# Gelu's half of the hidden product apart, table loads ahead, PSUM as VectorE's second input, and the order of work laid out anew

### What is the reference?

```python
def _silu(x): ...
def reference(...):
    x = L0_attn_x                                   # 32 x 256 x 128
    mod = (_silu(L0_c) @ L0_wmod).reshape(32, 6, 1, -1)
    sa, ca, ga, sb, cb, gb = ...                    # six vectors of each batch; |ga|, |gb| at least 0.25
    h = _layernorm(x, axis=-1) * (1 + ca) + sa
    x = x + ga * _L0_attn_ref(h, ...)
    h = _layernorm(x, axis=-1) * (1 + cb) + sb
    return x + gb * _L0_ffn_ref(h, ...)

def _L0_attn_ref(x, ...):                           # D, H, NSEG = 128, 16, 8
    long_out = _mha(x, lt_w_in, lt_b_in, lt_w_out, lt_b_out, H)
    seg = jnp.argmax(x @ protos.T, axis=-1)
    same = seg[:, :, None] == seg[:, None, :]
    short_out = _mha(x, st_w_in, st_b_in, st_w_out, st_b_out, H, mask=same)
    ...                                             # a token alone in its segment keeps x
    return jnp.concatenate([long_out, short_out], axis=-1) @ fus_w.T + fus_b

def _layer(x, wqkv, qs, ksc, wo, lg, lb, w1, b1, w2, b2):   # twice; 8 heads of 64, HID = 341
    h = shift_token(x)
    q, k, v = jnp.split(h @ wqkv, 3, axis=-1)
    ...
    q = l2norm(q) * qs
    k = l2norm(k) * ksc
    q, k = rotary_xpos(q, k)                        # q*cos*scale + rotate_half(q)*sin*scale
    o = local_attention(q, k, v)                    # windows of 64, each with the one before it
    x = x + o @ wo
    h = shift_token(x)
    mu, var = h.mean(-1, keepdims=True), h.var(-1, keepdims=True)
    h = (h - mu) / jnp.sqrt(var + 1e-05) * lg + lb
    a, g = jnp.split(h @ w1 + b1, 2, axis=-1)
    return x + (a * jax.nn.gelu(g, approximate=False)) @ w2 + b2
```

### What does the change do?

- The hidden product, one step of six matmuls into three banks, becomes two steps of three matmuls into two banks each: Gelu's half first, then the half that it gates. Gelu waits for the first alone.
- ScalarE's table is loaded before the waits of the first step that needs another table, where before the Gelu table was loaded at Gelu and the other one straight after it.
- In the norm, the product with the variance and, for the first norm, the next one are written to PSUM, so that the second input of each last step comes from there or the first one does, with one SBUF input beside it. The cosine product of q is written in place over its PSUM bank, and the q sum reads it there; the bank is held until that sum.
- The transposed attention weights overlap in the bank by 64 columns, so that 320 columns are copied where it was 384; the first value product has 192 columns where it had 256.
- The reciprocal root of the first layer norm moves from ScalarE (and three small VectorE steps) to GpSimd, as a power of -0.5; the choice of the segment has one VectorE step fewer in depth.
- The planner counts table loads, TensorE's changes of tile shape and other durations, and all of `WHEN` is new.

```diff
-                op("rot_sin", *vj, on="pool", us=1.5, after=[("qkv_copy", *vj)], opens=[("rot2", "ROT2", *vj)], closes=[("QS", *vj)])
-                op("rot_cos", *vj, on="dve", us=0.67, after=[("qkv_copy", *vj)], opens=[("rot1", "ROT1", *vj)], closes=[("QKV", *vj)])
+                op("rot_sin", *vj, on="pool", us=1.7, after=[("qkv_copy", *vj)], opens=[("rot2", "ROT2", *vj)], closes=[("QS", *vj)])
+                op("rot_cos", *vj, on="dve", us=0.61, after=[("qkv_copy", *vj)], opens=[("rot1", "ROT1", *vj)] if j > 1 else [],
+                   closes=[("QKV", *vj)] if j > 1 else [])
...
-            op("rot_sum", *vj, on="dve", us=0.6 if j < 2 else 1.33,
-               after=[("rot_sin", *vj), ("rot_cos", *vj)] + ([("rnorm_step", *v)] if j > 1 else []), closes=[("ROT2", *vj)])
+            op("rot_sum", *vj, on="dve", us=0.61 if j < 2 else 1.35,
+               after=[("rot_sin", *vj), ("rot_cos", *vj)] + ([("rnorm_step", *v)] if j > 1 else []),
+               opens=[("rot1", "ROT1", *vj)] if j < 2 else [], closes=[("ROT2", *vj)] + ([("QKV", *vj)] if j < 2 else []))
...
-        op("ga", *v, on="pe", us=2.76, lag=0.2, after=[("f_h", b, 1 + l)],
-           opens=[("bank", "GA", *v, t) for t in range(HCH)] + [("gat", "GAT", *v), ("gel", "GELS", *v)], closes=[("HF", b, 1 + l)])
-        op("ga_gelu", *v, on="act", us=3.7, after=[("ga", *v)])
+        op("gg", *v, on="pe", us=1.38, lag=0.2, after=[("f_h", b, 1 + l)], opens=[("bank", "GG", *v, i) for i in range(2)],
+           closes=[("HF", b, 1 + l)])
+        op("ga", *v, on="pe", us=1.38, lag=0.2, after=[("f_h", b, 1 + l)], opens=[("bank", "GA", *v, i) for i in range(2)],
+           closes=[("HF", b, 1 + l)])
+        op("ga_gelu", *v, on="act", us=1.12, after=[("gg", *v)], opens=[("gel", "GELS", *v)], closes=[("GG", *v, i) for i in range(2)])
         for t in range(HCH):
-            op("ga_gate", *v, t, on="dve", us=0.395, after=[("ga_gelu", *v)] + ([("ga_gate", *v, t - 1)] if t else []), closes=[("GA", *v, t), *([("GELS", *v)] if t == HCH - 1 else [])])
+            op("ga_gate", *v, t, on="dve", us=0.395, after=[("ga_gelu", *v), ("ga", *v)] + ([("ga_gate", *v, t - 1)] if t else []),
+               opens=[] if t else [("gat", "GAT", *v)], closes=[[], [("GA", *v, 0)], [("GA", *v, 1), ("GELS", *v)]][t])
...
+            if on == "pe" and TILES.get(n[0]) != tile:
+                start = max(start, free[on] + DRAIN_US)
+            if on == "act" and TABLES.get(n[0], tables) != tables:
+                start = max(start, free[on] + TABLE_US)
...
+        if on == "pe":
+            us, first_us = PRODUCT_US[n[0]]
+            us = CLOCK * (us + (first_us if TILES.get(n[0]) != tile or start > free[on] + 0.03 else 0))
+            tile = TILES.get(n[0])
+        elif on == "act":
+            tables = TABLES.get(n[0], tables)
...
-HOP_US = 0.06
+HOP_US = 0.08
+TABLE_US = 1.283
+
+
+TILES = {"s": "64x128", "st": "64x128", "ls": "64x128", "pv": "128x32", "lo": "128x64"}
+DRAIN_US = 0.094
+CLOCK = 1.1
+PRODUCT_US = {
+    "xnt": (0.436, 0.055), "qk": (0.862, 0.1), "v": (0.865, 0.1), "logit": (0.38, 0.07), "oht": (0.22, 0), "sing": (0.11, 0),
+    "s": (0.228, 0), "mturn": (0.12, 0), "st": (0.228, 0), "pv": (0.86, 0.05), "oq": (0.436, 0.055), "ont": (0.436, 0.057),
+    "proj": (0.43, 0.1), "fus": (0.862, 0.1), "f_mean": (0.431, 0.1), "f_var": (0.431, 0.1), "qkv": (0.86, 0.1),
+    "turn": (0.436, 0.055), "ls": (0.553, 0.1), "lt": (0.327, 0.055), "lo": (0.523, 0.05), "wo": (1.726, 0.1),
+    "gg": (1.28, 0.1), "ga": (1.28, 0.1), "w2": (1.3, 0.1), "out": (0.22, 0.055)}
+TABLES = {"ga_gelu": "gelu", "st_exp": "exp", "f_rstd": "exp", "rnorm": "exp", "ls_exp": "exp"}
...
-PERIOD_US = 115.2741
+PERIOD_US = 87.3199
...
-    "stats": {(): 166.85},
-    "rstd": {(): 179.16},
...
+    "stats": {(): 102.071},
+    "xrstd": {(): 111.571},
+    "norm": {(): 132.826},
...
+            def xrstd(b):
+                settle("xrstd", b)
+                pool.wait_ge(*done("stats", b))
+                if b >= 1:
+                    pool.wait_ge(*done("norm", b - 1))
+                pool.tensor_scalar(xve[:], xmv[:, :, 1], LN_EPS, None, ALU.add).then_inc(pow_step, 1)
+                pool.wait_ge(pow_step, POWS[("xrstd", b)])
+                pool.tensor_tensor(xrs[:], xve[:], minus_half[:, :].broadcast_to([P, NT]), ALU.pow).then_inc(end("xrstd", b), 1)
...
-                act.activation(PTs[:, slot("PTS", b, l, h)], bank("LT", b, l, h)[:, 0:3 * P], ACT.Copy).then_inc(end("lt_copy", b, l, h), 1)
+                act.activation(PTs[:, slot("PTS", b, l, h)], bank("LT", b, l, h)[:, 0:2 * P + WIN], ACT.Copy).then_inc(end("lt_copy", b, l, h), 1)
...
             def ga_gelu(b, l):
-                act.wait_ge(*done("ga", b, l))
-                last = turn_of("ga_gelu", b, l)
-                if last:
-                    for t in range(HCH):
-                        act.wait_ge(*done("ga_gate", *GELUS[last - 1], t))
+                for sm, n in freed("GELS", b, l):
+                    act.wait_ge(sm, n)
+                act.wait_ge(*done("gg", b, l))
                 for t in range(HCH):
                     m = HSZ[t]
-                    ins = act.activation(gel[0:m, t, :], bank("GA", b, l, t)[0:m, 0:S], ACT.Gelu, bias=cv(f"b1g{l}{t}")[0:m, :])
+                    ins = act.activation(gel[0:m, slot("GELS", b, l), t, :], bank("GG", b, l, t // 2)[0:m, S * (t % 2):S * (t % 2) + S],
+                                         ACT.Gelu, bias=cv(f"b1g{l}{t}")[0:m, :])
                 ins.then_inc(end("ga_gelu", b, l), 1)
-                act.preload_act_table_set(EXP_TABLES)
...
+            def table(name):
+                return "gelu_and_others" if name == "ga_gelu" else EXP_TABLES if name in ("st_exp", "f_rstd", "rnorm", "ls_exp") else None
+
+            steps = {"h": h_, "xb": xb_, "oht_copy": oht_copy, "qk_copy": qk_copy, "st_exp": st_exp, "pv_copy": pv_copy, "f_sq": f_sq,
+                     "f_rstd": f_rstd, "qkv_copy": qkv_copy, "rnorm": rnorm, "turn_copy": turn_copy, "ls_exp": ls_exp,
+                     "lt_copy": lt_copy, "lo_copy": lo_copy, "ga_gelu": ga_gelu, "out_copy": out_copy}
+            loaded = EXP_TABLES
+            for _, n in PLAN:
+                if n[0] in steps:
+                    if table(n[0]) not in (None, loaded):
+                        loaded = table(n[0])
+                        act.preload_act_table_set(loaded)
+                    steps[n[0]](*n[1:])
...
+                for t in range(NT):
+                    dve.scalar_tensor_tensor(out=lwt[:, t, :], in0=lg[:, t, :], scalar=lmax[:, t:t + 1], in1=rev[:, t, :],
+                                             op0=ALU.is_ge, op1=ALU.mult).then_inc(hot_step, 1)
...
             def f_h(b, n):
                 s, i = slot("NF", b, n), HSTEPS[b, n]
-                xc, ln = xcF[:, s], lnF[:, s]
+                xc, mean, var = xcF[:, s], half("MEAN", b, n), half("VAR", b, n)
                 dve.wait_ge(*done("f_rstd", b, n))
-                dve.tensor_tensor(xc, half("MEAN", b, n), rsF[:, s], ALU.mult).then_inc(f_h_step, 1)
-                dve.scalar_tensor_tensor(out=ln, in0=half("VAR", b, n), scalar=LN_EPS, in1=sqF[:, s],
-                                         op0=ALU.add, op1=ALU.mult).then_inc(f_h_step, 1)
+                dve.tensor_tensor(xc, mean, rsF[:, s], ALU.mult).then_inc(f_h_step, 1)
+                dve.scalar_tensor_tensor(out=var, in0=var, scalar=LN_EPS, in1=sqF[:, s], op0=ALU.add, op1=ALU.mult)\
+                    .then_inc(f_h_step, 1)
                 dve.wait_ge(f_h_step, i + 2)
                 if n:
                     for sm, m in freed("HF", b, n):
                         dve.wait_ge(sm, m)
-                    dve.scalar_tensor_tensor(out=hF[:, slot("HF", b, n)], in0=ln, scalar=-3.0, in1=xc, op0=ALU.add, op1=ALU.mult)\
+                    dve.scalar_tensor_tensor(out=hF[:, slot("HF", b, n)], in0=var, scalar=-3.0, in1=xc, op0=ALU.add, op1=ALU.mult)\
                         .then_inc(end("f_h", b, n), 1)
                     return
-                dve.scalar_tensor_tensor(out=xc, in0=ln, scalar=-3.0, in1=xc, op0=ALU.add, op1=ALU.mult).then_inc(f_h_step, 1)
+                dve.scalar_tensor_tensor(out=mean, in0=var, scalar=-3.0, in1=xc, op0=ALU.add, op1=ALU.mult).then_inc(f_h_step, 1)
                 dve.wait_ge(f_h_step, i + 3)
-                dve.tensor_scalar(yT[:, b % NF], xc, mods[:, b, 4:5], mods[:, b, 3:4], ALU.mult, ALU.add).then_inc(end("f_h", b, n), 1)
+                dve.tensor_scalar(yT[:, b % NF], mean, mods[:, b, 4:5], mods[:, b, 3:4], ALU.mult, ALU.add).then_inc(end("f_h", b, n), 1)
...
             def rot_cos(b, l, j):
+                q = bank("QKV", b, l, j).rearrange("p (h d) -> p h d", h=FH)
                 dve.wait_ge(*done("qkv_copy", b, l, j))
-                for sm, n in freed("ROT1", b, l, j):
+                for sm, n in freed("ROT1", b, l, j) if j > 1 else []:
                     dve.wait_ge(sm, n)
```

(93 more changed lines are left out.)

247 lines of the change are left out of this document (92 added, 155 removed), and 18 rows, old and new, of the table WHEN.

### What does the profiler show before the change?

The page is one execution under the profiler, slowest core; times in us unless marked ns, Lnnn a source line. Parts: engine busy times, 40 slices in busy tenths (PEclk is TensorE's granted clock), DMA queues, the critical chain, the costliest instruction groups (busy, mean ns, idle before and its releaser), DMA issues.

```text
span 3182.6 us, 62699 instructions
## 1 busy us (share of the span) xinstructions
PE 2648.7 (83%) x19213; PEld 1539.7 (48%) x19213; DVE 2218.5 (70%) x6133; ACT 2256.2 (71%) x5571; POOL 1118.6 (35%) x2060
## 2 busy tenths in 40 slices
PE   2688888888888888888888888888888888888876
PEld 2354455444445445545545445544445545445543
DVE  3566677777778877667777667876667776667753
ACT  0477777777777777777777777777777777777773
POOL 1133333343334334333333333433333333333331
PEclk7799999999999999999999999999999999999997
DMA  3111000111100011110011110011110011100000
GB/s 101 35 34 36 26 27 21 36 36 36 33 28 27 23 36 37 36 31 27 20 32 36 36 31 27 20 31 37 36 31 28 18 34 36 36 30 23 20 3 2
DMA packets 97415, 98.29 MB, mean 31 GB/s; under 512 B 7428, under 2 KB 83652, under 8 KB 96964
## 3 DMA queue, kind: packets, MB, share of 16 engines
q1 hardware_dynamic: 97092, 94.29, 9.5%
HBM read 59.62 MB, written 29.36 MB: 28 GB/s over the span
## 4 chain that ended last, share of the span: by engine, by line
PE 42%; ACT 21%; DVE 18%; issue 13%; POOL 2%; DMA 1%; SPq 1%; DVEq 0%; ACTq 0%; POOLq 0%
PE banks L1387 4%; PE banks L1420 4%; PE banks L1436 4%; PE banks L1447 3%; PE banks L1470 3%; ACT PT L823 3%; PE banks L1459 3%; PE banks L1299 3%; PE banks L1332 3%; PE banks L1410 3%; PE banks L1319 3%; DVE negm L1050 2%; PE banks L1412 2%; DVE rot L1144 2%; ACT gel L903 2%
## 5 line engine op out<-in xcount | busy, mean ns | idle before, releaser
L729 POOL TENSOR_SCALAR Pr<-Pr,rsum 128x128 f32<-128x128 f32 (+1 forms) x1024 | 395.3, 402 | 1073.8 <-DVE rsum L1175 1073.1
L1050 DVE TENSOR_REDUCE negm<-banks 128x4 f32<-128x1024 f32 x512 | 620.3, 1218 | 54.7 <-PE banks L1299 51.8
L823 ACT ACTIVATE PT<-banks 128x1024 f32<-128x1024 f32 x512 | 513.7, 1027 | 155.5 <-PE banks L1319 154.3
L761 POOL TENSOR_TENSOR rot<-qs,rope 128x256 f32<-128x256 f32 x512 | 390.9, 797 | 136.5 <-ACT qs L854 133.8
L1387 PE MATMUL banks<-fqkv,sh 128*128 128x512 f32 x768 | 377.8, 615 | 13.6 <-DVE rot L1144 8.8
L879 ACT ACTIVATE Pr<-Sm,nmx 128x128 f32<-128x128 f32 x512 | 203.8, 398 | 246.7 <-DVE nmx L1169 240.5
L1420 PE MATMUL banks<-con,Pr 128*128 128x128 f32 x1536 | 275.8, 289 | 40.3 <-POOL Pr L729 33.3
L748 POOL COPY sh<-yT 64x256 f32<-64x256 f32 x128 | 50.2, 393 | 731.2 <-DVE yT L1196 404.5
L1332 PE MATMUL banks<-PT,vaug 128*32 128x256 f32 x4096 | 288.7, 401 | 7.7 <-ACT PT L823 6.7
L1299 PE MATMUL banks<-KA,QA 56*128 56x256 bf16 x2048 | 214.7, 292 | 91.2 <-DMA KA<-scratch 28.4
L1319 PE MATMUL banks<-QA,KA 58*128 58x256 bf16 x2048 | 201.2, 282 | 88.4 <-ACT PT L823 62.4
(11 more groups left out here) (181 smaller groups left out, 5407.1 us busy)
## 6 DMA issues: line engine op xcount, KB each, us to landing
scratch<-parts SPq DMA_DIRECT2D x64, 384.0 KB, 2.8
QA<-scratch SPq DMA_DIRECT2D x128, 96.0 KB
KA<-scratch SPq DMA_DIRECT2D x128, 96.0 KB
QA<-scratch SPq DMA_DIRECT2D x128, 64.0 KB
KA<-scratch SPq DMA_DIRECT2D x128, 64.0 KB
xt<-x_dram SPq DMA_DIRECT2D x32, 128.0 KB, 2.8
QA<-scratch SPq DMA_DIRECT2D x128, 32.0 KB
KA<-scratch SPq DMA_DIRECT2D x128, 32.0 KB
```

Source lines behind the costliest of these rows:

```text
L729: ins = pool.tensor_scalar(v, v, rsum[:, s, t:t + 1], 1.0, ALU.mult, ALU.mult)
L761: ins = pool.tensor_tensor(r[:, :, hf * z:hf * z + hf], q[:, :, hf * (1 - z):hf * (1 - z) + hf], sn[:, :, hf * z:hf * z + hf].broadcast_to ...
L823: act.activation(PT[:, slot("P", b, p)], pair("ST", b, p), ACT.Exp).then_inc(end("st_exp", b, p), 1)
L1050: dve.tensor_reduce(negm[:, :, :, p], pair("S", b, p), AX.X, ALU.max, negate=True).then_inc(end("s_max", b, p), 1)
```

### How fast was the old version?

| | before |
|---|---|
| time, median of 3 | 3179.76 us (3176.21 to 3193.84) |
| profiled execution, its own time | 3184.37 us |
| its span | 3182.6 us |
| granted TensorE clock, mean | 0.94 of full speed |
| ScalarE busy | 2256.2 us (71%) |
| GpSimd busy | 1118.6 us (35%) |

### What was expected?

No engine alone but a chain of waits across engines, 95.6 us a period, was taken as the bound. Terms of 5.2 us, cut to 4.1, times 31 periods give 127 us: 3180 falls to 3053 us, range 2940 to 3150.

### What happened to the run time?

The edit saved 7.1% of the run time.

| | before | after |
|---|---|---|
| time, median of 3 | 3179.76 us | 2959.06 us (2954.83 to 2959.26) |
| ratio to before | 1 | 0.9291, 95% interval 0.9246 to 0.9337 |
| span of the profiled execution | 3182.6 us | 2957.3 us |
| granted TensorE clock, mean | 0.94 | 0.978 |
| PE busy, the same 19213 matmuls | 2648.7 us | 2502.1 us |

The account below looks back on a forecast made before the run.

Parts of the forecast that it names:

- Gelu's half: Hidden product before Gelu, 2.84 us on the chain: Gelu starts after about half of it, 1.4 us earlier a period.
- The table loads: ScalarE's table loads on the chain, 0.46, 1.28 and 1.20 us a period, can fall into ScalarE's idle time.
- The q sum and the norm's last step: VectorE's two steps cost near the forms with one PSUM input, 680 and 417 ns: some 0.4 us a period together.
- The narrower weights: Attention transposes' eviction, 384 to 320 columns, and value product, 64 columns fewer: perhaps 0.5 us a period on the chain.
- Taking four fifths of the sum: Of 5.2 us saved a period, 4.1 us were taken, as other waits step in with TensorE 83% and ScalarE 71% busy.
- Banks taken longer: Rival: q's, Gelu's and gate's PSUM banks make products wait, 2.5 us a period beyond savings, 3257 us; slower by over 0.5%: 0.10.

### Why was the prediction right in direction and too small in size?

Forecast were 3053 us (2940 to 3150); measured 2959 us, 221 us off the time of before instead of 127. That lies inside the range, near its low end, but not by the mechanism alone: one term of the sum was too large, and what made up for it stood in no term.

**The main cause.** The new steps and forms, planned with the new durations, made most of it: with all of them in the order of before, the kernel took 3002.6 us, 5.5% under the kernel before (182 us under the 3184.2 us that this one took beside it). The new table of the order gave the rest, some 44 us, and only on top of them: with the steps of before in the new order the kernel took 3298.6 us, 3.7% slower than before. No single edit carries the 182 us. The largest that were parted lie at ScalarE's passage through Gelu. Taken out of the finished kernel one at a time, the later load of the exponential's table is worth 52 us (3011.4 us without it), Gelu's start after half the hidden product 41 us (3000.5 us). But these two put alone into the kernel before gave 35 us (3154.8 us), and the load alone nothing that can be measured (ratio 0.9974, 0.9944 to 1.0003). So the gains do not add up: what the load and the early start bring depends on the other steps. That a wait counts only once the waits beside it are gone is how I read this, not something a run parted.

**Gelu's half: 1.4 us of a period.** With Gelu waiting for both halves the finished kernel took 3000.5 us, 41 us more, or 1.3 us a batch. The early start is on the path and the size is near, in part by luck: PE busy rose by 23.9 us in that run for the same matmuls, a cost by TensorE's clock that the forecast did not hold.

**The table loads: 0.46, 1.28 and 1.20 us of a period fall into idle time.** This step was wrong for two of the three. The 0.46 us are the load behind the first layer's Gelu, and there the next step needs the exponential at once, so it stayed. The 1.28 us are Gelu's load in the second layer. It started ahead of the product's end in the kernel before too (1559.12 against 1559.52 us), held Gelu back by 0.90 us, and did not move: the chain after has a load in front of Gelu in both layers. In the first layer it had been hidden behind the product, and now that Gelu waits for half the product it is on the chain there too. Only the 1.20 us, the load behind the second layer's Gelu, moved, behind the last copies of turned q and k. Put back alone it cost 52 us (3011.4 us), 1.6 us a batch, not 2.9. PE busy rose by 34.4 us in that run, with the same matmuls in the same order.

**The q sum and the norm's last step: 0.4 us.** With both inputs of these steps in SBUF again the finished kernel took 2979.4 us, 20 us more, or 0.6 us a batch. The lengths came as forecast (684 and 424 ns), but not for the reason implied, a dearer form: in the kernel before the k sum has the same kinds of operands as the q sum and took 684 ns where the q sum took 904 ns. The time depended on what GpSimd did: q sums beside its rotation took 0.97 us, the others 0.68 us; last norm steps 0.85 and 0.42 us. In the finished kernel with SBUF inputs put back, the q sum took 686 ns and the rotation 765 instead of 729 ns.

**The narrower weights: 0.5 us.** With 384 columns copied and 256 in the first value product again the finished kernel took 2977.3 us, 18 us more, or 0.6 us a batch, loosely: the intervals of the ratios overlap.

**Taking four fifths of the sum for waits that step in.** This is the step that failed in size. (Four fifths of 5.2 us are 4.2 us, not 4.1; that changes the forecast by 2 to 3 us.) The sum of 5.2 us a period should not have been cut but added to: 7.7 us left the period. Two things were missing. The new order, named but given no term, was worth some 44 us by the medians. And TensorE's clock was no term at all: before, it fell to 0.66 and 0.50 behind the pauses around Gelu in the two layers; after, it stayed at 1.00 in the same places, and its mean over 1000 to 2000 us rose from 0.96 to 1.00. The 19213 matmuls took 146.6 us less busy time, of which the narrower product explains some 20 (PE busy rose by 20.0 us with the wide weights put back). The rest I read as the clock; no run changed the clock alone.

**Banks taken longer, so products would wait and the kernel be slower, 3257 us.** It did not come: the kernel is 221 us faster, and with q's banks free at once and SBUF inputs it was slower (2979.4 us), not faster. That run also got other banks from the planner, so whether held banks cost a part of what the forms bring was not parted from it.

**What stays open.** The kernel before with the load moved and Gelu's half apart took 3154.8 us, with all new steps 3002.6 us, in the same table of the order. These 152 us are not divided. PE busy differs by 63.3 us between the two (2589.5 against 2526.2), of which the narrower product is some 20, so a part is again the clock. In them are the PSUM inputs, the narrower weights, the root on GpSimd, the shorter choice of the segment, and the planner's durations. The last are no arithmetic of the kernel, but they decide which PSUM bank a product gets, and so whom it waits for: between these two kernels 80 of the 192 q, k and v products of batches 8 to 23 get a bank after another user. No run between these two held the banks fixed while the steps changed, or changed the durations alone.

### What carries over to other kernels?

Price a pause of TensorE with what follows it: read the granted clock of the stretches behind the pause, and let the waits saved there count more than their own length (the load moved here is 1.28 us and was worth 1.6 us a batch). An order tuned for one set of steps can hurt with another (3.7% slower here), so change steps and order together and test them crossed. Before counting a table load as saved, look at its start in the timeline: it may already run in a wait. Before counting a form as dearer, compare its instances beside a busy neighbour with those that run alone.

### What did the runs show of the hardware?

- **The clock can fall behind partial pauses.** In the kernel before TensorE was busy 2.94 and 2.12 us in two stretches of 4 us, and had 0.66 in the next; 2.33 us of 4, and 0.50 in the next. But behind 2.57 us of 4 it kept 1.00. With 3.09 us or more around Gelu in the kernel after it stayed at 1.00, and so it did with 2.92 and 2.81 us in the kernel with the new steps in the old order. The six matmuls behind the gate took 379 ns each as their median after, 631 ns before.
- **GpSimd and VectorE slow each other over SBUF.** The rotation took 797 ns in the kernel before, 729 ns when the q sum and the norm read an input from PSUM, and 765 ns with the SBUF inputs put back into it. In the kernel before a sum of two SBUF inputs took 0.97 us beside a rotation and 0.68 us without one; the last norm step took 0.85 and 0.42 us. With the SBUF inputs put back the sum kept 0.69 us even beside a rotation, and the rotation grew. The Trainium skill, "SBUF — State Buffer", section "Who interferes with whom", states that a VectorE instruction with two SBUF inputs contends with a GpSimd instruction that reads SBUF, and that the order of issue, not the shape of the operation, decides who is blocked. These rows agree with the first. That either side can be the one that waits agrees with the second, but no row shows the port itself or the order of issue as the reason, so this cause is inferred.
- **A table switch cost its load and no more.** Load from 1543.80 us, Gelu from 1545.10 us: 1.30 us for a load of 1.28 us, and the load began within 0.02 us of the copy's end. The Trainium skill, "ScalarE: Activation LUTs", section "What ACT_TABLE_LOAD costs", gives 1283 ns for the load, which agrees, and some 1380 ns of drain on top, which these rows do not show; the measurement decides.
